# Two half-height tiles for the output weights, and all row folds of the second batch on TensorE

## The diff under test

The weights lose their block dimension: each block's product takes only its own 64 rows of `wout` and `dcomp`, where it took all 128 with the other block's rows of the weights at zero. The sums on GpSimd are gone, and TensorE folds every piece of every slot. The mask of GpSimd's compares has a buffer of its own.

```diff
-    consts[:, ONE] = (k == NTHR) / QUARTERS
+    consts[:, ONE] = (k == NTHR) / HALVES
...
-        pair_sum = sb("pair_sum", [P, 2, BANK])
...
-        wbase = sb("wbase", [P, BLOCKS, HALVES, C])
-        wout = sb("wout", [P, B, BLOCKS, C, HALVES])
+        wbase = sb("wbase", [P, HALVES, C])
+        wout = sb("wout", [P, B, C, HALVES])
...
-        masks = [zin[:, :].bitcast(BF16), pair_sum[:, 0].bitcast(BF16)]
+        mask = sb("mask", [P, BANK], BF16)
...
-            return b * PIECES * CH + sum(1 if presummed(b, j) else PIECES for j in range(i))
+            return PIECES * number(b, i)
...
-        WOUT = BLOCKS + 1
+        WOUT = 2
+        KTILE = HALVES * KROWS
...
-                if not presummed(b, i):
-                    return
-                done = 2 * (i - EARLY)
-                wait_loaded(pool, b, i)
-
-                if presummed(b, i - 1):
-                    pool.wait_ge(folded, folds(b, i))
-                blocks = ring[:, slot(b, i)].rearrange("p k r f -> p k (r f)")
-                nc.gpsimd.tensor_tensor(pair_sum[:, :, :].rearrange("p n f -> p (n f)"), blocks[:, 0], blocks[:, 1],
-                                        ALU.add).then_inc(pairs_added, 1)
-                pool.wait_ge(pairs_added, done + 1)
-                nc.gpsimd.tensor_tensor(pair_sum[:, 0, :], pair_sum[:, 0, :], pair_sum[:, 1, :], ALU.add).then_inc(pairs_added, 1)
...
-                for k in range(BLOCKS):
-
-                    nc.vector.scalar_tensor_tensor(out=wout[:, b, k], in0=ps_h[:, 0:P].rearrange("p (c h) -> p c h", h=HALVES),
-                                                   scalar=float(NTOT // GROUP), in1=wbase[:, k].rearrange("p h c -> p c h"),
-                                                   op0=ALU.mult, op1=ALU.mult).then_inc(wout_done, 1)
+                nc.vector.scalar_tensor_tensor(out=wout[:, b], in0=ps_h[:, 0:P].rearrange("p (c h) -> p c h", h=HALVES),
+                                               scalar=float(NTOT // GROUP), in1=wbase[:, :, :].rearrange("p h c -> p c h"),
+                                               op0=ALU.mult, op1=ALU.mult).then_inc(wout_done, 1)
...
-                if presummed(b, i):
-                    if n < PIECES - 1:
-                        return
-
-                    pe.wait_ge(pairs_added, 2 * (i - EARLY + 1))
-                    sources = [pair_sum[:, 0, :]]
-                else:
-                    wait_loaded(pe, b, i)
-                    blocks = ring[:, slot(b, i)].rearrange("p k r f -> p k (r f)")[:, :, cols(n)]
-                    sources = [blocks[:, k] for k in range(BLOCKS)]
-                for k, source in enumerate(sources):
+                wait_loaded(pe, b, i)
+                blocks = ring[:, slot(b, i)].rearrange("p k r f -> p k (r f)")[:, :, cols(n)]
+                for k in range(BLOCKS):
                     for side in range(SIDES):
                         last = nc.tensor.matmul(sums[b][side * C:(side + 1) * C], con[:, FOLD:FOLD + C],
-                                                source[:, side * F:(side + 1) * F], start=(i + n + k == 0),
+                                                blocks[:, k, side * F:(side + 1) * F], start=(i + n + k == 0),
                                                 stop=(i == LAST and n == PIECES - 1 and k == BLOCKS - 1))
...
                 for k in range(BLOCKS):
-                    last = nc.tensor.matmul(ps_w[:, n, k], wout[:, b, k].rearrange("p c h -> p (c h)"),
-                                            dcomp[:, q % DEPTH, :], start=True, stop=True)
+                    rows = slice(k * KTILE, (k + 1) * KTILE)
+                    last = nc.tensor.matmul(ps_w[:, n, k], wout[rows, b].rearrange("p c h -> p (c h)"),
+                                            dcomp[rows, q % DEPTH, :], start=True, stop=True)
```

More of the change, by code:

```diff
@@ L168, in build @@
         rows_done = sem("rows_done")
-        pairs_added = sem("pairs_added")
         folded = sem("folded")
@@ L218, in wait_loaded @@
                 eng.wait_ge(loaded[g % IN_FLIGHT], 16 * (g // IN_FLIGHT + 1))
-        def presummed(b, i):
-            return b == 1 and EARLY <= i < LAST
         def is_end(b, i, n):
@@ L234, in pieces_by @@
             return sum(engine == comparer(p // PIECES // CH, p // PIECES % CH, p % PIECES) for p in range(q + 1))
-        def mask(i):
-            return masks[i > CH - TURN][:, 0:BANK]
         def folds(b, i):
-            return b * PIECES * CH + sum(1 if presummed(b, j) else PIECES for j in range(i))
+            return PIECES * number(b, i)
         NORM = 5
-        WOUT = BLOCKS + 1
+        WOUT = 2
+        KTILE = HALVES * KROWS
         LAST = CH - 1
@@ L317, in load_weights @@
                         row = (k * HALVES + h) * KROWS
-                        sp.dma_start(wbase[row:row + NTHR, k, h, :], wf2t).then_inc(weights, 16)
-                        sp.dma_start(wbase[row + NTHR:row + NTHR + 1, k, h, :],
+                        sp.dma_start(wbase[row:row + NTHR, h, :], wf2t).then_inc(weights, 16)
+                        sp.dma_start(wbase[row + NTHR:row + NTHR + 1, h, :],
                                      bf2.rearrange("(a c) -> a c", a=1)).then_inc(weights, 16)
@@ L361, in _ @@
             nc.gpsimd.memset(half_neg[:, :], -0.5)
-            nc.gpsimd.memset(wbase[:, :, :, :], 0.0).then_inc(cleared, 1)
-            def stats(b, i):
-                if not presummed(b, i):
-                    return
-                done = 2 * (i - EARLY)
-                wait_loaded(pool, b, i)
-                if presummed(b, i - 1):
-                    pool.wait_ge(folded, folds(b, i))
-                blocks = ring[:, slot(b, i)].rearrange("p k r f -> p k (r f)")
-                nc.gpsimd.tensor_tensor(pair_sum[:, :, :].rearrange("p n f -> p (n f)"), blocks[:, 0], blocks[:, 1],
-                                        ALU.add).then_inc(pairs_added, 1)
-                pool.wait_ge(pairs_added, done + 1)
-                nc.gpsimd.tensor_tensor(pair_sum[:, 0, :], pair_sum[:, 0, :], pair_sum[:, 1, :], ALU.add).then_inc(pairs_added, 1)
+            nc.gpsimd.memset(wbase[:, :, :], 0.0).then_inc(cleared, 1)
             def invert(b):
@@ L389, in compress @@
                 pool.wait_ge(masked, pieces_by("pool", q))
-                nc.gpsimd.tensor_tensor(d, d, mask(i), ALU.mult).then_inc(compared["pool"], 1)
+                nc.gpsimd.tensor_tensor(d, d, mask[:, :], ALU.mult).then_inc(compared["pool"], 1)
             pool.wait_ge(consts_loaded, 16)
@@ L395, in _ @@
             for i in range(CH):
-                if i < CH - TURN:
-                    stats(1, EARLY + i)
                 if i + 1 < CH:
@@ L433, in copy_s @@
                         act.wait_ge(compared["pool"], number_masked - 1)
-                    nc.scalar.activation(mask(i), ps_s[:, n], ACT.Relu, bias=neg_thr).then_inc(passed, 1)
+                    nc.scalar.activation(mask[:, :], ps_s[:, n], ACT.Relu, bias=neg_thr).then_inc(passed, 1)
                 nc.scalar.activation(dcomp[:, q % DEPTH, :], ps_s[:, n], ACT.Copy).then_inc(copied, 1)
@@ L438, in copy_s @@
                     act.wait_ge(passed, number_masked)
-                    nc.scalar.activation(mask(i), mask(i), ACT.Sign).then_inc(masked, 1)
+                    nc.scalar.activation(mask[:, :], mask[:, :], ACT.Sign).then_inc(masked, 1)
             def add_mean(b, i, n):
@@ L563, in out_weights @@
                 dve.wait_ge(rstd_spread, b + 1)
-                for k in range(BLOCKS):
-                    nc.vector.scalar_tensor_tensor(out=wout[:, b, k], in0=ps_h[:, 0:P].rearrange("p (c h) -> p c h", h=HALVES),
-                                                   scalar=float(NTOT // GROUP), in1=wbase[:, k].rearrange("p h c -> p c h"),
-                                                   op0=ALU.mult, op1=ALU.mult).then_inc(wout_done, 1)
-                dve.wait_ge(wout_done, WOUT * b + BLOCKS)
-                wv = wout[:, b].rearrange("p k c h -> p (k c h)")
+                nc.vector.scalar_tensor_tensor(out=wout[:, b], in0=ps_h[:, 0:P].rearrange("p (c h) -> p c h", h=HALVES),
+                                               scalar=float(NTOT // GROUP), in1=wbase[:, :, :].rearrange("p h c -> p c h"),
+                                               op0=ALU.mult, op1=ALU.mult).then_inc(wout_done, 1)
+                dve.wait_ge(wout_done, WOUT * b + 1)
+                wv = wout[:, b].rearrange("p c h -> p (c h)")
                 nc.vector.tensor_scalar(wv, wv, one_share, None, ALU.add).then_inc(wout_done, 1)
```

## The computation

```python
xn = _gn(x)                                   # (16, 64, 256, 256), float32
zt = _se_branch(mean(xn, axis=2), w1, b1, w2, b2)
zf = _se_branch(mean(xn, axis=3), w1, b1, w2, b2)
s = einsum('bctf,oc->botf', zf[:, :, :, None] * zt[:, :, None, :], wf) + bf
dcomp = where(s > THRESHOLDS[None, :, None, None], s, 0.0)        # 23 maps
gain = einsum('bktf,ck->bctf', dcomp, wf2) + bf2
return x + gain * xn
```

## Baseline

| | before |
|---|---|
| time, median of 3 runs | 261.49 us (261.02 to 263.24) |
| span of the profiled execution, slowest core | 256.4 us |
| TensorE busy | 199.4 us (78%) |
| VectorE busy | 213.1 us (83%) |
| ScalarE busy | 127.0 us (50%) |
| GpSimd busy | 61.6 us (24%) |
| DMA, mean over the span | 267 GB/s |

### Profiler output for the unedited kernel

How to read it: one execution, slowest core, us unless ns; L and a number is a source line. 1 busy time by engine, 2 the same in 40 slices (tenths; PEclk the granted TensorE clock), 3 DMA queues, 4 the chain that set the end, 5 groups by cost and what they waited for, 6 DMA issues and landing times.

```text
span 256.4 us, 2287 instructions; the slowest of 8 cores (250.2 to 256.4 us)
## 1 busy us (share of the span) xinstructions
PE 199.4 (78%) x744; PEld 88.6 (35%) x744; DVE 213.1 (83%) x277; ACT 127.0 (50%) x171; POOL 61.6 (24%) x46
## 2 busy tenths in 40 slices
PE   0086765676459698878859788989989999999991
PEld 0053332343324243223213233444434444444440
DVE  6374567776636879999999999988989999999992
ACT  2000000000001138667656658856998888888873
POOL 0000000000000508977758698230210000000000
PEclk9999599979959869999997979999999999999998
DMA  6986999999992396669999989622776677676688
GB/s 137 273 275 167 303 303 331 318 336 340 285 341 98 119 343 257 248 189 295 291 360 267 367 277 368 247 113 93 263 293 273 259 286 283 241 295 273 245 319 311
DMA packets 20040, 68.46 MB, mean 267 GB/s; under 512 B 1883, under 2 KB 2779, under 8 KB 20028
## 3 DMA queue, kind: packets, MB, share of 16 engines
q1 hardware_dynamic: 20028, 68.31, 77.1%
HBM read 33.96 MB, written 33.55 MB: 263 GB/s over the span
## 4 chain that ended last, share of the span: by engine, by line
PE 32%; DMA 29%; DVE 21%; SPq 8%; ACT 3%; issue 3%; POOL 2%; POOLq 0%; ACTq 0%; DVEq 0%
PE ps_w L744 24%; DMA ring<-x 24%; DVE ring L597 9%; DVE bn L508 8%; DMA out<-ring 4%; PE ps_s L732 3%; PE ps_f L687 3%; DVE dcomp L581 3%; SPq L275 2%; ACT ring L453 1%; SPq L319 1%; DMA stacked<-gates 1%; POOL pair_sum L374 1%; SPq L318 1%; POOL pair_sum L377 1%
## 5 line engine op out<-in xcount | busy, mean ns | idle before, releaser
L744 PE MATMUL ps_w<-dcomp,wout 128*128 128x512 f32 x256 | 125.5, 615 | 5.4 <-DVE ring L597 4.7
L508 DVE BATCH_NORM_STATS2 bn<-ring 128x6 f32<-128x512 f32 x128 | 81.1, 688 | 23.3 <-DMA ring<-x 23.3
L453 ACT ACTIVATE ring<-ring,mean 128x1024 f32<-128x1024 f32 x63 | 72.1, 1148 | 30.5 <-DVE ring L597 30.5
L597 DVE SCALAR_TENSOR_TENSOR ring<-ring,mean,ps_w 128x1024 f32<-128x1024 f32 x63 | 80.1, 1273 | 3.1 <-PE ps_w L744 3.0
L744 PEld LDWEIGHTS ps_w<-dcomp,wout 128*128 128x128 f32 x256 | 49.1, 196 | 58.2 <-issue 54.8
L687 PE MATMUL ps_w<-ring,con 128*64 128x256 f32 x256 | 37.5, 451 | 29.7 <-DMA ring<-x 16.2
L581 DVE SCALAR_TENSOR_TENSOR dcomp<-dcomp,con 128x512 f32<-128x512 f32 x49 | 43.7, 896 | 1.2 <-ACT dcomp L436 1.2
L436 ACT ACTIVATE dcomp<-ps_s 128x512 f32<-128x512 f32 x64 | 37.1, 583 | 6.3 <-PE ps_s L732 6.3
L687 PEld LDWEIGHTS ps_w<-ring,con 128*64 128x64 f32 x256 | 20.6, 162 | 46.1 <-DMA ring<-x 20.5
L410 ACT ACTIVATE square<-bn 128x128 bf16<-128x128 f32 x2 | 0.7, 371 | 66.3 <-DVE bn L508 66.3
L374 POOL TENSOR_TENSOR pair_sum<-ring 128x1024 f32<-128x1024 f32 x11 | 25.9, 2352 | 19.5 <-DMA ring<-x 19.5
(11 more groups left out here) (50 smaller groups left out, 55.2 us busy)
## 6 DMA issues: line engine op xcount, KB each, us to landing
ring<-x SPq DMA_DIRECT2D x30, 1024.0 KB, 12.4
out<-ring SPq DMA_DIRECT2D x29, 1024.0 KB, 4.3
out<-ring SPq DMA_DIRECT2D x5, 512.0 KB, 3.2
ring<-x SPq DMA_DIRECT2D x4, 512.0 KB, 10.7
stacked<-zin SPq DMA_DIRECT2D x4, 128.0 KB, 3.1
out<-ring SPq DMA_DIRECT2D x2, 256.0 KB, 3.2
stacked<-gates SPq DMA_DIRECT2D x2, 128.0 KB, 3.1
sel<-selectors SPq DMA_DIRECT2D x1, 194.0 KB
```

The lines of the kernel that those rows point to most:

```text
L453: nc.scalar.activation(xs, xs, ACT.Identity, bias=mean[:, b, 0:1]).then_inc(out_ready, 1)
L508: last = nc.vector.bn_stats(bn[:, row:row + 2].rearrange("p r m -> p (r m)"), ring[:, slot(b, i), k, 2 * j:2 * j + 2].rearrange("p r f -> ...
L597: nc.vector.scalar_tensor_tensor(out=xs, in0=xs, scalar=mean[:, b, 0:1], in1=ps_w[:, n], op0=ALU.subtract, op1=ALU.mult).then_inc(scaled, 1)
L744: last = nc.tensor.matmul(ps_w[:, n, k], wout[:, b, k].rearrange("p c h -> p (c h)"), dcomp[:, q % DEPTH, :], start=True, stop=True)
```

## Expected

VectorE was taken to bound the first output stage and TensorE the last, where VectorE would take over. Gains of 4 us and 3 us make 7 us off 261.5, or 254.5 us, range 247 to 263.

## On the chip

New time over old: 0.987, so faster.

| | before | after |
|---|---|---|
| time, median of 21 runs each | 260.03 us | 257.51 us |
| ratio to before | | 0.987 (95% interval 0.984 to 0.990) |
| span of the profiled execution, slowest core | 256.4 us | 253.8 us |
| spans of the eight cores in it | 250.2 to 256.4 us | 241.4 to 253.8 us |
| TensorE busy | 199.4 us | 184.5 us |

The kernel is 1.3% faster. The time of an execution lies some 1.7 us above its longest span: it was 255.54 us for the profiled one of after.

A forecast was written before the change was run, and what follows sets the result against it.

The forecast's parts named there:

- VectorE paces the first output stage, and GpSimd's sums slow its compares: First output stage: VectorE busy 69.75 of 70 us; compares average 1317 ns beside GpSimd's sums, 746 in the last stage.
- The output products on two row tiles will overlap: Output-weight products: row tiles write different banks, so pairs overlap, probably 1.3 us each; tile-shape changes may cost 0.1 to 0.2.
- TensorE needs about 2.9 us of a 3.1 us period in the first output stage: First output stage: TensorE needs some 2.9 us of a roughly 3.1 us period, so part of the gain may be lost.
- The folds were sized nearly rightly: TensorE's folds: 0.23 us each; four per piece where one stood on average add 0.68 us.
- 4 us gained in the first output stage, of 6 us of compares: First output stage: about 11 compares, 0.57 us each, give back 6 us of VectorE's path; 4 us counted.
- 3 us in the last stage, as VectorE takes over: Last stage: TensorE's period becomes 1.7 to 1.85 us, VectorE's 1.77 takes over; some 0.1 us on 30 pieces, 3 us.
- the transition was taken as unchanged: Between the two output stages: the forecast sum has no term for it, only those of the first and last stage.
- The strongest way against: Output stages: row tiles do not overlap, or drain at each change; 272 us; slower by over 1% given 0.15.

## Looking back

### Why the prediction was right in direction and twice too large

The forecast was 254.5 us, 7 us or 2.7% less; the kernel gained 1.3% (0.984 to 0.990 of before), and its 257.51 us lies in the stated range of 247 to 263. The forecast started from 261.5 us, the median of three runs; over twenty-one it is 260.03, so that the forecast time was missed by 3 us although the gain fell 3.7 us short. That the time lies so well inside the range is in part luck.

The main cause of the measured gain is that the two parts free each other. Without GpSimd's sums VectorE's compares fall from 1317 to 734 ns, and with the row tiles a pair of output products falls from 1.72 to 1.06 us, which makes the room on TensorE that the added folds need. Each part alone is worth nothing: with the folds moved and the products on 128 rows the kernel took 1.003 of before (0.998 to 1.008), with the row tiles and the sums left on GpSimd 1.0025 (0.999 to 1.007); with both it takes 0.987.

In what follows the first output stage runs from the output weights of batch 0 to VectorE's reduction of the row statistics of batch 1, the transition from there to the output weights of batch 1, and the last stage to the end. All eight cores were read, in two profiles of the kernel after. Point by point:

- VectorE paces the first output stage, and GpSimd's sums slow its compares: right. Only the compare suffers. In the trace before, one took 2.74 us while a sum of 2.35 us ran on GpSimd (core 3, at 130.85 us), and the scaling, which reads one operand from PSUM, took 1.27 us in both stages. By the Trainium skill, page "SBUF — State Buffer", section "SBUF: two separate sides", VectorE and GpSimd share a port pair as an exclusive lock, which binds VectorE's operations with two SBUF inputs against a GpSimd operation that reads SBUF and makes the loser wait out the whole instruction. The trace agrees: 1317 ns beside the sums, 734 without, and the compare of 2.74 us began 0.15 us after the sum and ended 0.54 us after its end.
- The output products on two row tiles will overlap, a pair will take 1.3 us, and each change of tile shape may cost 0.1 to 0.2 us: overlap right, size too careful. A pair takes 1.06 us. From the start of the spread to that of the products it takes 0.31 us (129.60 to 129.91 in after), against 0.22 before, so this change of shape costs some 0.1 us, an estimate from these two. The Trainium skill, page "TensorEngine Tiling (Array Packing)", section "Key Properties", says that changing the tiling mode drains the engine; the 0.1 us agrees in kind.
- TensorE needs about 2.9 us of a 3.1 us period in the first output stage: too high. A pair, four folds and a spread take 2.39 us in after (1.06 + 1.02 + 0.31). With the products on 128 rows they take 3.05 us, and that kernel gained nothing. The folds were sized nearly rightly: 1.02 us for four, where 0.9 was forecast.
- 4 us gained in the first output stage, of 6 us of compares: 3.8 us in one profile, 1.8 in the other. The rest went into a wait of VectorE for products: 2.5 and 4.3 us on the average core, where it was 0.6 before. 2.3 and 3.7 us of it came within 5 us behind a fold that had waited for its load. TensorE's folds had waited in this stage before, too, for GpSimd's sums (8.6 us on the average core; now 5.9 and 7.3, for the loads), without holding VectorE up. The clock goes with it: in the two profiles half clock filled 13 and 15% of the stage, but 73 and 77% of VectorE's wait came with the clock below full in the 3 us before. Late load and low clock mostly come together, and which of them is needed was not separated.
- 3 us in the last stage, as VectorE takes over: 2.3 and 1.2 us. VectorE did take over, at a period of 1.85 us instead of 1.94; the forecast had 1.7 to 1.85. In the second profile the clock fell at the start of this stage on four cores, for some 10 us, and the stage took 70.7 to 71.0 us on them; with no fall there it takes about 69.
- The step that failed is one that the sum did not hold: the transition was taken as unchanged. With shorter products TensorE idles for 1.68 us, as a rule, ahead of the first small products of batch 1's gates (0.9 before). On thirteen of sixteen cores profiled the granted clock fell from 1.0 to 0.5 in the transition, for up to 18 us: on ten in this wait or up to 2 us behind it, on three 1 to 2 us ahead of it, among the small products of the group sums and behind a wait of 0.6 to 1.0 us for these. TensorE counts as busy for 15.00 of 15 us once the clock is down. Cores without a fall need 16.8 us for the transition, those with 3.4 us at half clock 18.0 to 19.8, with 6.8 us 18.4 to 18.7, with 14 to 15 us 20.7 to 20.9, with 17 to 18 us 22.1. Before it was 17.6 us on all eight. On average this took back 2.3 and 1.5 us. With one pair of products issued three times in that wait, 1.7 us of useless work, fourteen of sixteen cores took 16.8 or 16.9 us. The wait is not enough by itself: with the folds moved and the products on 128 rows it lasted 1.85 us on all eight cores, and six kept the clock. So the thinner work of the shorter products counts as well; how much each does was not separated. The Trainium skill, page "TensorE: Matmul & The Clock Gate", section "Part 1: The HAM clock gate", says that the throttle is the default and that activity releases it. The falls around the wait agree, and so does the kept clock under denser work; that matmuls without a recorded gap left the clock at half for 15 us does not fit that sentence as it stands.
- The strongest way against, row tiles without overlap and drains at each change, did not come: the overlap is there in every stage. Its price of 272 us does not follow from its terms, either. They add up to 27.6 us of TensorE's time, and the engine with time to spare in the first output stage was TensorE (58.23 of 70 us busy) and not VectorE (69.75 of 70); less these 11.8 us it would have been some 277 us, an estimate.

The stage means add up to a gain of 4.7 us for the average core in the first profile and 1.1 in the second (starts included), around the 3.3 us that the ratio stands for (0.0129 x 260.0). Single executions lie that far apart. The profiled one of before was a short one, 253.3 us on the average core against 255.0 in 22 others (253.0 to 256.8), and so was the first of after, 248.7 us against 250.5 in 13 others; the second of after, 252.2 us, was an ordinary one of its chip (252.0 in five). So the stage gains read from these profiles are good to 1 or 2 us.

Of the 3.7 us missing from the forecast, the transition accounts for 1.5 to 2.3 us on the average core. That the clock is behind it is shown: with the wait filled, on the same chip, the transition was 2.1 us shorter in the profiles, and the average core's span 2.6 us shorter over the executions (252.0 and 249.4 us). Of the time, which is the slowest core's, it is not shown to explain any: 257.83 and 256.84 us overlap. The rest lies in the two output stages, which gave 3.8 and 1.8 us where 4 was forecast, and 2.3 and 1.2 where 3 was. The length of the first goes with the clock too: over the forty cores of the five profiles with both parts, those with under 7 us at half clock in it took 74.3 us on average, those with over 15 us 77.5. Whether the clock lengthens the stage, or late loads do both, was not tested.

### What to carry to other kernels

Work moved off one engine pays only if the engine that takes it has room, so price the two parts of such a change together: here each alone gave nothing and both gave 1.3%. After making TensorE faster, look at each wait that grows between its bursts, core by core, and at the granted clock behind it. Here a little useless work in such a wait cost nothing and kept the clock on most cores, but whether that moves the slowest core's time has to be measured by itself. Single executions of one kernel differ by several microseconds on the average core; before adding up stages from one profile of each kernel, see where these profiles lie among the other executions.

### What the runs showed of the hardware

- Two float32 products on 64-row tiles, writing different PSUM banks, took 1.06 us as a pair at full clock; the same two on 128 rows took 1.72. The overlap is large, not complete, when each pair stands between matmuls of another shape.
- A wait of 1.68 us among thin work, in the same place of the same program, went with a fall to half clock on some cores and with full clock on others (three of sixteen kept it throughout the transition); the wait of 0.9 us of the kernel before, with full clock on all eight. With full-height products around it, a wait of 1.85 us in this place went with full clock on six of eight cores and with a fall of 3.4 us on two. Where three waits of 0.5 to 1.2 us followed each other as the last stage began, with the first wait filled, the clock fell on eleven of sixteen cores.
- Half clock can last for 15 us and more under matmuls that the trace shows without a gap, here the mix of small and 64-row products of the transition: 15.00 of 15 us busy at 0.50.
- With the row tiles and GpSimd's sums together, TensorE was at half clock for 35 us of the first output stage on the average core (5 us before), and the stage took 78.3 us against 77.8: here, where VectorE set the pace, the clock cost next to nothing.
